# Query and key copies issued part by part, with a new weave of two streams and new fillers

**Trace summary.** How to read it: one execution, slowest core, us unless ns; L and a number is a source line. 1 busy time by engine, 2 the same in 40 slices (tenths; PEclk the granted TensorE clock), 3 DMA queues, 4 the chain that set the end, 5 groups by cost and what they waited for, 6 DMA issues and landing times. The chain is left out here.

```text
span 1437.5 us, 28155 instructions
## 1 busy us (share of the span) xinstructions
PE 1276.6 (89%) x10796; PEld 775.5 (54%) x10820; DVE 944.4 (66%) x2923; ACT 723.6 (50%) x1245; POOL 437.3 (30%) x763
## 2 busy tenths in 40 slices
...
DMA packets 37206, 28.83 MB, mean 20 GB/s; under 512 B 7960, under 2 KB 36304, under 8 KB 37072
## 3 DMA queue, kind: packets, MB, share of 16 engines
...
## 5 line engine op out<-in xcount | busy, mean ns | idle before, releaser
L1013 DVE TENSOR_REDUCE left<-bank 128x4 f32<-128x512 f32 x280 | 184.4, 682 | 28.6 <-PE bank L1277 26.9
L864 ACT ACTIVATE right<-bank 128x512 f32<-128x512 f32 x280 | 158.5, 597 | 83.1 <-PE bank L1387 74.5
L820 ACT ACTIVATE left<-bank 128x512 f32<-128x512 f32 x280 | 160.1, 599 | 78.5 <-PE bank L1298 77.3
L734 POOL TENSOR_SCALAR_AFFINE_SELECT left<-left 128x512 f32<-128x512 f32 (+1 forms) x144 | 82.5, 587 | 323.4 <-ACT left L820 289.9
L1211 PE MATMUL bank<-right,pairs 128*128 128x512 f16 x588 | 152.6, 381 | 16.1 <-DVE right L1092 8.4
L754 POOL TENSOR_SCALAR right<-right 128x1024 f32<-128x1024 f32 x168 | 151.8, 903 | 14.7
L734 POOL TENSOR_SCALAR_AFFINE_SELECT right<-right 128x256 f32<-128x256 f32 (+1 forms) x240 | 99.0, 424 | 152.4 <-ACT right L864 143.0
L1275 PE MATMUL bank<-left 128*128 128x512 f16 (+1 forms) x448 | 118.5, 314 | 28.0 <-DVE left L1013 21.6
L1113 DVE SCALAR_TENSOR_TENSOR right<-bank,right 128x128 f32<-128x128 f32 x448 | 125.7, 342 | 11.8 <-PE bank L1363 6.9
L1413 PE MATMUL bank<-right 128*32 128x256 f32 (+3 forms) x1792 | 133.1, 435 | 0.0
L1363 PEld LDWEIGHTS bank<-ew,right 128*128 128x128 f32 x896 | 114.1, 191 | 27.7 <-DVE right L1102 13.0
...
## 6 DMA issues: line engine op xcount, KB each, us to landing
...
```

The costliest lines, as they stand in the source:

```text
L734: return pool.affine_select(out=v, in_=v, compare_op=ALU.is_ge, fill=fill, base=0, pattern=[[0, heads], [1, P]], channel_multiplier=-1)
L820: act.activation(h.probs[:, g % 2, u * S:(u + 1) * S], ps[:, :], ACT.Exp).then_inc(h.act, 1)
L864: act.activation(h.wts[:, p % 2, u * S:(u + 1) * S], ps[:, :], ACT.Square, bias=1.0, scale=FEAT ** -0.5).then_inc(h.act, 1)
L1013: dve.tensor_reduce(h.bmax[:, u * NT:(u + 1) * NT], ps[:, :].rearrange("p (b k) -> p b k", k=P), AX.X, ALU.max).then_inc(h.dve, 1)
```

**Starting point.**

- time, median of 3: 1442.21 us (1438.7 to 1444.28)
- profiled execution: 1439.49 us, its span 1437.5 us
- mean granted clock of TensorE: 0.983
- TensorE busy: 1276.6 us (89%)
- VectorE busy: 944.4 us (66%)
- ScalarE busy: 723.6 us (50%)
- GpSimd busy: 437.3 us (30%)
- VectorE waiting for the copies of `qkv0` (L678): 1.9 us in all, 2 times
- VectorE waiting for the copies of `qk1` (L690): 19.4 us in all, 8 times
- one copy of `qkv0`, issue to landing: 1.9 us median

**Task.**

```python
x = x + 0.5 * low_rank_ffn(layernorm(x))          # 128 -> 32 -> 512 gelu -> 32 -> 128
x = x + softmax_attention(layernorm(x))           # 16 heads of 8, causal, layernorm inside, Wo
x = x + 0.5 * low_rank_ffn(layernorm(x))
x = x + 0.5 * moe(layernorm(x))                   # shared silu part, 8 experts, top 2 by sigmoid gates
x = x + taylor_attention(layernorm(x))            # 16 heads, features 1, q, q*q; causal; Wo
x = x + 0.5 * moe(layernorm(x))
```

**Change tried.** Three things are changed. The copies of both attentions are issued in another order: each head group's high parts first, each behind a wait of its own, and the low parts behind theirs. The strings of TensorE, VectorE, ScalarE and GpSimd are replaced (SyncE's is not). The table of fillers is replaced: 378 fillers before, 341 after.

```diff
             def qkv0(h, it, _n, step):
-                sp.wait_ge(h.dve, drained(h, it, step, "k"))
                 for g in range(NG):
                     rows = slice(32 * g, 32 * g + 32)
-                    for dst, parts in ((h.q0a, (h.q0h, h.q0h, h.q0l)), (h.kall, (h.k0h, h.k0l, h.k0h))):
-                        for a, part in enumerate(parts):
-                            sp.dma_start(dst[32 * a:32 * a + 32, g, :], part[rows, :]).then_inc(h.qk0_laid[g], 16)
+
+                    def lay(dst, a, part):
+                        sp.dma_start(dst[32 * a:32 * a + 32, g, :], part[rows, :]).then_inc(h.qk0_laid[g], 16)
+
+                    if g == 0:
+                        sp.wait_ge(h.hi_ready, it * 2 + 1)
+                    lay(h.q0a, 0, h.q0h)
+                    lay(h.q0a, 1, h.q0h)
+                    if g == 0:
+                        sp.wait_ge(h.hi_ready, it * 2 + 2)
+                    lay(h.kall, 0, h.k0h)
+                    lay(h.kall, 2, h.k0h)
+                    if g == 0:
+                        sp.wait_ge(h.dve, drained(h, it, step, "q"))
+                    lay(h.q0a, 2, h.q0l)
+                    if g == 0:
+                        sp.wait_ge(h.dve, drained(h, it, step, "k"))
+                    lay(h.kall, 1, h.k0l)
...
             def qk1(h, it, _n, step):
-                sp.wait_ge(h.dve, drained(h, it, step, "k1"))
                 for n in range(4):
                     rows = slice(32 * n, 32 * n + 32)
-                    for dst, parts in ((h.q1a, (h.q1h, h.q1h, h.q1l)), (h.k1a, (h.k1h, h.k1l, h.k1h))):
-                        for a, part in enumerate(parts):
-                            sp.dma_start(dst[32 * a:32 * a + 32, n:NPAIR:4, :], part[rows, :, :])\
-                              .then_inc(h.qk1_laid[n], 16)
+
+                    def lay(dst, a, part):
+                        sp.dma_start(dst[32 * a:32 * a + 32, n:NPAIR:4, :], part[rows, :, :])\
+                          .then_inc(h.qk1_laid[n], 16)
+
+                    if n == 0:
+                        sp.wait_ge(h.hi_ready, it * 4 + 2)
+                    lay(h.q1a, 0, h.q1h)
+                    lay(h.q1a, 1, h.q1h)
+                    if n == 0:
+                        sp.wait_ge(h.dve, drained(h, it, step, "q1"))
+                    lay(h.q1a, 2, h.q1l)
+                    if n == 0:
+                        sp.wait_ge(h.hi_ready, it * 4 + 4)
+                    lay(h.k1a, 0, h.k1h)
+                    lay(h.k1a, 2, h.k1h)
+                    if n == 0:
+                        sp.wait_ge(h.dve, drained(h, it, step, "k1"))
+                    lay(h.k1a, 1, h.k1l)
```

One steady turn of the table of fillers and one line of TensorE's string:

```diff
 WARM = {
...
-    ("B2", 2, "scale 0"): 8, ("B2", 2, "scale 4"): 5, ("A1", 4, "down0 0"): 4, ("B2", 2, "router 1"): 4,
-    ("A1", 4, "norm 1"): 7, ("B2", 3, "split 0"): 14, ("A1", 4, "shift 0"): 1, ("A1", 4, "shift 1"): 2,
+    ("B2", 2, "scale 4"): 5, ("A1", 4, "down0 0"): 4, ("B2", 2, "router 1"): 1, ("A1", 4, "norm 1"): 10,
+    ("B2", 3, "split 0"): 22, ("B2", 3, "router 0"): 2, ("B2", 3, "split 1"): 3, ("B2", 3, "scale 0"): 6,
...
         "pe": """
...
-            LLRLRRLRRRRRRRRLLLRLRRRRRRRRRLLLRRLRRRLRLRLRRLRRRRRRRRRRLLLLRRLRLLLRRRLRRLLLRLRRRRLLLRRLRRRLLLLLRRRR
+            LLRLRRLRRRRRRRRLLLRRLRRRRRRRRLLLRRLRRLRRLRLRRLRRRRRRRRRRLLLLRRLRLLLRRRLRRRLLLLRRRRLLLLRRRRLLRLLLRRRR
```

More of the change, by code:

```diff
@@ L187 @@
[L187 to L200, removed]
+            RRRRLLLLLRLLRLLRRRLLLLRRRRLLLLLLLLLLLLLLLLLRRRRRRRRRRRLRLRLRRRRLRRLLRLRLRRLRLRRLLLRRLRRRLLLLRLLLRRLL
@@ new lines @@
+            LRRLLLRRRLLLRRLLLRRRLLRLRRLRRLLLRRRLLLRLLLRRLRLLRRLRLLLLLRRLLRLRRLRRRLLRLLRLRRRRLLRRRLLLLLLRLLRLRLLL
+            RRRLRRRRRRRLLLRRRRLRRRLLLLRRRLRLLLRRRRLLLLRLLLLRLRRLLLLLLLLLLLRRRRLLLLLLRRLLLRLLRRLLLRRRRRRLLRLLLLLL
+            LLRRRLLLRLLLRLLLLLLLLLLLLLRRRLLLRLLRLRLLRRLLRLLRRLLLLRRRLLLLLRLLRRLLRLRLLRRLLLRRRLRRRLRLLLLRLLRLLLRR
+            LLRLRRLRRRRRRRRLLLRRLRRRRRRRRLLLRRLRRLRRLRLRRLRRRRRRRRRRLLLLRRLRLLLRRRLRRRLLLLRRRRLLLLRRRRLLRLLLRRRR
+            RLLLLRRLLLLRLLLRRRRRRRLRLLRLLLLLLLLRRRLLLRLLLRLLLLLLLLLLLLLRRRLLLRLRLRLLLLLRRLLRLRRLLLRRRLLLLLRLLRRL
@@ new lines @@
+            LLRRLRLRLRRRLLLRRLRLRLLLRLRLLLRLRLLRLRRLRRRRRRRRLLLRRLRRRRRRRRLLLRRLRRLRRLRLRRLRRRRRRRRRRLLLLRRLRLLL
+            RRRLRRRLLLLRRRRLLLRLRLLRRRLLLRRRRRLLLLRRLLLLRLRRLLLRRRRRRLLLRLLLLLLLRRRLLLRLLLRLLLLLLLLLLLLLRRLLRLRL
+            LRLRRRLLLLRLLRRLLLLRRRLLLLLLRLRLRLLRRLRLRLRRLLLRRRRLLLRLLRLLRLLRLRLLRLRLRRRRRRRRRLLLRRLRRRRRRRRLLLRR
+            LRRLRRLRLRRLRRRRRRRRRRLLLLRRLRLLLRRRLRRLLLRLRRRRRLLLLRRRLLLLRLRRRRRLLLLRRLLLLRLLLRRLRRRRRRLLRLLLLLLL
+            LRRRLLLRLLLRLLLLLLLLLLLLLRRLLRLRLLRLLLRLRRRLLLRRLLLLRRRLLLLLRLLRRLLLRRLLRRLLLRRRLRRLRLLLLRLLRLRLLRRL
@@ new lines @@
+            LRLRRLRRRRRRRRLLLRRLRRRRRRRRLLLRRLRRLRRLRLRRLRRRRRRRRRRLLLLRRLRLLLRRRLRRRLLLLRRRRLLLLRRRLLLRLRLLLLRR
+            RRRLRRLLLLRLLRRLLRRRRRRLLLRLLLLLLLRRRLLLRLLLRLLLLLLLLLLLLLRRRLLLRLLLRRLRRLLLRLLLRRLLLRRRLLLLLRLLRRLR
+            LLRLRLRLRRRLRLLRRLRLLLLLRLRLLRRLLLRLRRLRRRRRRRRLLLRRLRRRRRRRRLLLRRLRRLRRLRLRRLRRRRRRRRRRLLLLRRLRLLLR
+            RRLRRRLLLLRRRRLLLRLLLRRRLLRLLLLLRRRRRLLLRRLLRLLLRRRRRRRRLLLRLLLLLLLRRRLLLRLLLRLLLLLLLLLLRRRLLLRLRLRL
+            RRLLRLLRRLLLRRRLLLLLLLLLLLLLRLLLRLLLRLRLLRLLRLRLLRLRRRLRRLRLLRLLRLRRLRRRRRLLLRRRRRRLRRRRRRRRLLLRRLRR
@@ L201 @@
+            RRLRRLLLRRRRRRRLLLLRLLRRRLRRRRRLLLLLLLRRRLRRLRRRRRRRRRLLLRLRRRRRLRRRLLRRLRRRRRRRLLLLLLRRRLLLRLLLLLLL
+            LLRLLRRRLLLLRLLLRRLLLRRRLLRRLLLLRRRLLRRRRLLRLLRRLLLRLRRRRRLLRRRLRRLRLLRRLLRRRRLLLLLRRRLRLRLRLLRLRRLL
+            RLRLRLLRRLRRRRRRLLLRLRRLRRRRLRRRRLLRRLRRRLLLRRRLRRRLRRRRLRRRRRLR
         """,
         "dve": """
-            LLRRLRLLRRLLLLLLRRRRRRLLLRRLLLLLLLLLLLLLLLRLLRRRRRRRRRRRRRLLLRRRRRLLRRLLRRRRLLLLRRLLRRRRLLLLLLLRRRLL
-            LLRRLLRRLLLRRRRLLLLRRRRLLRLLRRRRLLLLRRLLLLRRLLLLLLRRRRLLLRRLLRRLLRRRRLLRRRRRRRRRLLLLLLLLLLLLRRLLLLLL
@@ L205 @@
[L205 to L219, removed]
@@ L220 @@
-            RRRRRRRRLLLLLLLLLLLLLLLLLLLLLLLLLLLLLLLLLLLLLLLLRRRRRRRRRRRRRRRRRRRRRRRRRLLLLLLRRRRRRRRLLLLLLLLLLRRR
-            RLLLLRRRLLLLRRRRRRLLLLLRRRRRRRRRRLRRRRLRRRLRLRLRRLRRRLRLRRRRRRLR
+            RRLLRLLLRRLLLLLRRRLRRRLLLRRLLLLLLLLLLLLLRLLLRRRRRRRRRRRRLRRRLRLLRRLLRRRRLLLLRRLLRRLLRRRRLLLLLLLRRRLL
+            RRLLRRLLLLLRRLLRRLLRRRRLLRRRLLLLRRLLRRLLLLRRLLLLRRRRLLLLLRRLLRRLLRRLLRRRRRRRRRRRLLLLLLLLLLLLRRLLLLLL
+            LLRRRRRRRRRRRRLLLRRRRRLRRRLLRRRRLLLLRRLLLLLLLLLLRRRLRLLRRRLLLLLLLLLLRLLLRRLLLRLLRRRLRLLRRRRLLRLLRLLL
@@ new lines @@
+            LRLLRLLLRLLLLLLLLRRLLLLLLLLLLLLLRRRRRRLLLLLLLLLLRRRRRRLLLLLLLLLLLLLLLLLLLLLLLLLLLLLLLLRRRRRRRRRRRRRR
+            RRRRRRRRRRRLRRRRLLRRRRLLRRRRRRRLLRRRRRRLLLLLLRRRRRRRRRRLRRRRRLLRRRLLLRLLRRLRRLLRLRLRLRLRLRLRRRRLRLLR
+            LLRLLLRRLLLRRRRLRRLRRLLRLLRRLLLLRLLLLRLLLRLLLLLLLLLLRRLLLLLLLLLLLLLLLRRRRRRLLLLLLRRRRRRLLLLLLLLLLLLL
+            LLLLLLLLLLLLLLLLLLLRRRRRRRRRRRRRRRRRRRRRRRRRLRRRRLLRRRRLLRRRRRRRLLRRRRRRLLLLLLRRRRRRRRRRLRRRRRLLLLLR
+            RRRLLRRLRRLLRLRLRLRLRLRRRRRLRLLRLLRLLLRRLLLRLLRRRLLLRRRRRLLRRLLLLRLLLLRLLLRLLLLLLLLLLLLRRLLLLLLLLLRR
@@ new lines @@
+            RRRRLLLLLLRRRLLLLRRRLLLLLLLLLLLLLLLLLLLLLLLLLLLLLLLLRRRRRRRRRRRRRRRRRRRRRRRRRLRRRRLLRRRRLLRRRRRRRLLR
+            RRRRRLLLLLLRRRRRRRRRRLRRRRRLLLLLRRRRLLRRLRRLLRRLRLRLRLRLRLRRRLRLLRLLRLLLRRLLLRLRRRLRRLLRRRLLRLLRLLLL
+            RLLRLLLRLLLLLLLLRRLLLLLLLLLLLLLRRRRRRLLLLRRRLLLLLLLLRRRLLLLLLLLLLLLLLLLLLLLLLLLLLLLLLRRRRRRRRRRRRRRR
+            RRRRRRRRRRLRRRRRRRRLLLRRRRLRRRLLRRRRRRLLLLLLRRRRRRRRRRLRRRRRLLLLLRRRRLLRRLRRLLRLRLRLRLRLRLRRRRLRLLRL
+            LRLLLRRLLLRLRRRLLLRRRRRLLRLLRLLLLRLLRLLLRLLLLLLLLRRLLLLLLLLLLLRRRRRRLLLLLLRRRLLLLLLRRRLLLLLLLLLLLLLL
@@ new lines @@
+            LLLLLLLLLLLLLLLLLLRRRRRRRRRRRRRRRRRRRRRRRRRLRRRRLLRRRRLLRRRRRRRLLRRRRRRLLLLLLRRRRRRRRRRLRRRRLLRLLLRR
+            RRLLRRLRRLLRLRLRLRLRLLRLRLRRRLRLLRLLRLLLRRLLRRRRLRRLLRRRLLRRLLLLRLLLLRLLLRLLLLLLLLLLRRLLRRRRRRLLLLLR
+            RRLLLLLLRRRLLLLLLLLLLLLLLLLLLLLLLLLLLLLLLLLLLLLLLLLLRRRRRRRRRRRRRRRRRRRRRRRRRRRRRRRRRLLLLRRRRRRRLLRR
+            RRRRLLLLLLLLLLRRRRRRRRRRRRRRLRLRRLLRLLLLRLRRLRRRRLRRRLRRLRRRRLRRLLRRRRRRLLLLLLRRLLLRRRRRLLLRRRRRRRRR
+            RRRRRRRRLLLLLLLLLLLLLLLLLLLLLLLLLLLLLLLLLLLLLLLLLLLLLLRRRRRRRRRRRRRRRRRRRRRRRRRRRRRRRRRLLLLLLLLLLLLR
@@ L222 @@
+            RRRLLRRRLLLLLRRRRRRLLLLRRRRRRRRRRLRRRRRLRRLRLRLRRLRRRRLRLRRRRRLR
         """,
         "act": """
[L224 to L227, removed]
@@ L228 @@
-            LLRRRRRRRRRLLLLLRRRRRRRRRRRLLLLLRRRRRLLRRRLRRRRRRRLLLLLRRRLLLLRRRRRRRRRRLLLLRLRRRRRRRRRRRRRRRRLLLLLL
-            LLLLLLLLLRLLLLLRRRRRRRRLLLLLLLLLLRRRRLLLRLLLLLLLLLLLLRLLLLLRRRLLRLLRLLRLLRRRLLLLRRLLLLLLRRRRLLLLLRRL
-            LRRLLRRLLLRLRRLRLRLRRLLLLRLRRRLLLLLRRRRRRRRRRRLLLLLRRRRRRRRRLLLLRRRLRRLRLRRLRRRRRRRRRRLLLLLLLLLRRRRR
-            RRRRRLLLLRLRRRRRRRRRRRRRRRRLLLLLLLLLLLLLLLRRRLLLLLRRRRRRLLLLLLLLRRRRLLLLLRLLLLLLLLLLRLLLLLLLRRRLLRLL
-            RLLRLLRRLLRLLRRLLLLRLLRRLLLRLLLLRRRRRLLRRLLRRRLLLLRRLLLLRRLLLLLLRRRLRRRRRRRRRRRLLLLLRRRRRRRRRLLLLLRR
@@ L233 @@
```

(46 more changed lines are left out.)

21 lines of the change are left out of this document (19 added, 2 removed), and 34 rows, old and new, of the table WARM.

**After the run.** Faster: a run takes 1.7% less time than it did.

| | before | changed |
|---|---|---|
| time, median | 1442.27 us | 1416.39 us (1414.83 to 1418.04, 4 executions) |
| ratio | | 0.9828, 95% interval 0.981 to 0.9846 |
| span of the profiled execution | 1437.5 us | 1415.7 us |
| TensorE busy, idle | 1276.6, 160.9 us | 1269.3, 146.4 us |
| fillers | 378 | 341 |

The change saves 25.9 us; 1426 was forecast. Of the 21.8 us between the two spans, 7.3 us is TensorE's busy time and 14.5 us its idle time.

The account below looks back on a forecast made before the run. The prediction took TensorE to set the pace, busy 1276.6 of 1437.5 us, with much of its idle time ending on VectorE. From 1442 us it took 12 for copies and weave and 4 for fillers: 1426 us, between 1406 and 1444.

Parts of the forecast that it names:

- Issuing starts 1.6 us sooner in the first attention, 3 us in the second, and all four groups land that much earlier: SyncE's copies of q and k: issuing no longer waits for the last low parts, gaining 1.6 us and some 3 us.
- the start of the first padding at 529.40 as six issues and a landing after 523.66: First attention, kernel before: padding start explained by six issues (3.8 us) and about 1.9 us of landing after 523.66.
- Copies and strings give 12 us of the 21 that VectorE waited for copies: VectorE's copy waits, 1.9 us first kind and 19.4 second: earlier issuing and new weave were taken to save 12 us.
- The 37 fillers that go give 4 of their 10.5 us, as most stand ahead of a wait: TensorE's fillers, 378 to 341: worth 10.5 us if TensorE is never idle in their place; 4 us taken.
- The clock, at 0.983, has almost nothing to give: TensorE's granted clock averages 0.983, so almost nothing to win from it and something to lose.
- It ends slower if fewer fillers let the clock fall: Fewer fillers before first scaling and second router: half clock some 3 us per turn, about 1455 us; slower by over 0.5%: 0.13.

**Why the prediction was right in its direction and short in its size.**

**The main cause.** The changed kernel is 25.9 us faster because the copies of queries and keys are issued earlier and the order of the engines was set anew for it; each needs the other. The early copies alone gave 6.9 us, the new strings alone cost 6.2 us, and both together, with the old fillers, took 14.4 us off: under the new strings the early copies are worth 20.7 us. The new table of fillers, the products that TensorE runs ahead of its waits, gave the other 11.4 us. New strings and fillers with the old copies gave nothing measurable (1440.6 against 1442.2 us). With the new strings and fillers in place the early copies are worth 24.2 us, 10.4 for the first attention and 12.2 for the second. The forecast, 1426 us, was made of 12 us for copies and strings and 4 us for the fillers; the first was 2.4 us short, the second 7.4.

**The mechanism.** In the first attention the new order of VectorE does the other stream's chain of gate steps between the high and the low parts of q and k; before, that chain came behind the low parts. In a steady turn SyncE starts the copies at 512.30 us, 0.02 us after the high part of q, and the low parts are finished at 515.48. From the high part of q to the start of the first group's padding it is 6.36 us; it was 7.42 in the kernel before, 7.43 with the early copies alone (521.08 to 528.51) and 8.29 with the new strings and fillers and the old copies (520.98 to 529.27). In the last of these VectorE waited 2.04 us at that place for the landing, and TensorE 1.70 us behind it, 10.3 us over the kernel against 1.3. So with the old order the early copies change nothing at this place, as VectorE has other work in front; with the new order the old copies come too late. The second attention's padding comes 1.0 us sooner, counted from the low parts of q. The two places make about 2.1 of the 3.3 us that a steady turn is shorter. The strings were changed in all four engines at once, so it is not shown that moving this chain is what counts in them. The Trainium skill, "DMA: Bandwidth & Descriptors", "Rules for kernel authors", says to issue a DMA early, compute meanwhile and wait late; the trace of the changed kernel agrees, as VectorE no longer waits for the copies of the first attention (1.9 us before, 0 now).

**Issuing starts 1.6 us sooner in the first attention, 3 us in the second, and all four groups land that much earlier: right for the copies alone.** With the old strings issuing began 1.6 and 3.1 us ahead of the last low part. With the new ones it is 3.2 us (512.30 to 515.48) and 3.1 us (572.88 to 575.97). But the 3.2 us are not all won: the low parts come 3.20 us after the high part of q instead of 1.65, the first group's low copies wait for them, and the last of the 24 issues ends 16.1 us after the high part of q (528.42 - 512.28), before 16.8 (538.80 - 521.98). The prediction also reads the start of the first padding at 529.40 as six issues and a landing after 523.66. The trace shows no wait there: VectorE was busy with the chain and an expert step until then, and the two times only fall together.

**Copies and strings give 12 us of the 21 that VectorE waited for copies: near, and partly by luck.** Together, with the old fillers, they took 1427.75 us, 14.4 us under the kernel before: 6.9 for the copies, 7.6 more for the strings on top of them (1435.33 to 1427.75 us). But the waits are no measure of it. VectorE's waits for the copies fell from 21.3 to 11.5 us, less than the gain, and the copies of the first attention, which were only 1.9 of the 21 us, are worth 10.4 us in the changed kernel.

**The 37 fillers that go give 4 of their 10.5 us, as most stand ahead of a wait: this step failed.** The new table gave 11.4 us in the kernel with new copies and strings (1427.75 to 1416.39 us) and 7.8 us without the new copies (1448.40 to 1440.62). The prediction took it that TensorE would mostly stand idle where the fillers had run. In the profiled executions with the old and the new table, copies and strings being the same, the fillers' busy time fell by 7.8 us (108.3 to 100.5), TensorE's busy time by 6.8 (1276.1 to 1269.3), and its idle time did not grow but fell by 2.3 (148.7 to 146.4). The prediction also counted fillers only as time taken off. The table moves them as well: 93 instead of 49 stand ahead of the transposes of the layer norms of half B (the last three blocks), 47 instead of 73 ahead of the scalings, and TensorE's longest wait ahead of those transposes went from 5.4 to 1.5 us. How the 11.4 us divide between fewer fillers and their places was not isolated; no run had 341 fillers at other places.

**The clock, at 0.983, has almost nothing to give: near against the kernel before, and short in what the strings do to it.** The median granted clock was 0.982 before and 0.9845 in the changed kernel. But the new strings under the old table had 0.977 without and 0.978 with the early copies, and the new table brought it back up. What that is worth is open: the profiled executions with the old and the new table had 0.980 and 0.982 and spans 9.1 us apart, so most of the 9.1 us is not the mean clock (0.002 of 1416 us is under 3 us), and the changed kernel took 1417.46 us at 0.982 and 1415.32 at 0.992. The Trainium skill, "TensorE: Matmul & The Clock Gate", "Part 1: The HAM clock gate (the "warmup" mystery)", says that the array's clock is halved or whole by how busy it has lately been. With the new strings and old fillers and copies the trace agrees: after idle gaps of 2.02 and 1.15 us a product of 128x384 took 0.53 us instead of 0.33, at a granted clock of 0.50.

**It ends slower if fewer fillers let the clock fall: the wrong way round.** It was the old table, with more fillers, that had the lower clock under the new strings: 0.977 against 0.9855 with the old copies (1448.4 and 1440.6 us, ten executions each), 0.978 against 0.9845 with the new ones.
